# Products over 96 channels split into stacks of 128, 128 and 32 rows, in a cross-attention and feed-forward kernel

## The chip, the cores and the metric

The kernel runs on one core of one Trainium2 chip. The metric is device time in microseconds (us), the median of three runs: 694.62 us before the change (694.57 to 695.12). The core's engines are TensorE (PE, with its weight loads as PEld), VectorE (DVE), ScalarE (ACT), GpSimd (POOL) and SyncE (SP), which here issues all transfers.

## The reference

For each of 64 batches there are 128 tokens of 128 channels (`x`) and a context of 77 keys of 96 channels (`ctx_768`). All is float32.

```
x = x + cross_attention(layernorm(x), ctx, Wq, Wk, Wv, Wo, bo)      # 16 heads of 64
x = x + ffn(layernorm(x), w_gate, w_up, w_down)                     # hidden size 512

cross_attention:  q = x @ Wq;  k = ctx @ Wk;  v = ctx @ Wv           # Wk, Wv: 96 x 1024
                  attn = softmax(q k^T / 8) per head
                  out = (attn v over all heads) @ Wo + bo
ffn:              silu(q8(x) @ t(w_gate)) * (q8(x) @ t(w_up)), then q8(.) @ t(w_down)
                  q8: rounded to 8 bits per row;  t: weights rounded to -1, 0, 1 times a scale
```

## The kernel before

The keys' and queries' weights are folded: for each head, A = Wq Wk^T / 8 (made once, kept transposed as `at`), and G = A ctx^T, 128 channels by 77 keys, so that the scores of a head are layernorm(x) G. In the same way the values' and output weights are folded into W' = Wv Wo (`wp`), and V = ctx W' is 77 keys by 128 channels for each head. The product of probabilities and V, summed over heads, is then directly the attention's output.

TensorE reads these operands in a reduced float32 form (fp32r), so G, V and the scores are made of three products each: the leading part times the leading part, and both cross terms with the rest (hi times hi, hi times lo, lo times hi). For G (`make_g`, lines 912 to 917) and V (`make_v`, lines 972 to 989) each of the three sums over 96 channels, that is 96 rows of the array.

Batches are taken one at a time in 64 steps, and four more steps drain the pipeline. G is made for groups of four batches (308 columns), one head at a time, four heads in each step for the group after (`make_next_g`, lines 945 to 953); all go through one PSUM bank, `g_ps`. V is made for eight batches in 20 fills of 4 heads by up to 128 keys (512 columns), three or two fills a step, all in bank `v_ps` after the first 15; V goes to memory and comes back as `vp` in the layout of the projection. A step also holds the scores (9 matmuls, L1059 to L1063), ten transposes of the batch before's probabilities (L1021), the projection (L1037, 10 products, each recorded twice), and the feed-forward part of batches two to four steps back (transposes L1073 and L1084, gate L1109, up L1118, down L1092). ACT copies results out of PSUM (G twice: L494 the leading part and L518 in full; V: L526), DVE does the softmax's maxima, shifts and sums and the normalisations, POOL subtracts for the rest of G (L412) and scales the probabilities (L419).

Each engine has its own program. Its order is written by hand in a function `step`, which is called for every step: a sequence of calls such as `make_scores()`, `make_next_g(0)`, `transpose_p(0)`. Engines wait for each other by counting semaphores; an engine that waits holds all that stands behind it. Steps in which `i == 0` also do the setup: loading and folding the weights (`make_a`, L927; `make_wp`, L970, both products over 64 rows), the first 16 heads of G through four banks, and the ternary weights. A head's rest at setup is subtracted by DVE (L654 for `at`, L788 for `wp`, L662 for the first G).

Of the kernel before, what the change touches and what calls it, by code (L numbers as in the profile page):

```python
# [5 lines left out]
F32 = mybir.dt.float32  # L6
# [21 lines left out]
S_HEADS = (6, 6, 4)  # L28

# [68 lines left out]
def build(nc, x_d, ctx_d, wq_d, wk_d, wv_d, wo_d, bo_d, wf_d, vp_d, out_d):  # L98
    with ExitStack() as stack:
# [11 lines left out]
        wp_hi = sb("wp_hi", [CTX_DIM, HEADS, DIM], F32R)  # L111
        wp_lo = sb("wp_lo", [CTX_DIM, HEADS, DIM], F32R)
# [59 lines left out]
        wk_raw, wv_raw = (vst.rearrange("p a n -> p (a n)")[:, n * 8 * CTX_DIM:(n + 1) * 8 * CTX_DIM]  # L172
                          .rearrange("p (h d) -> p h d", d=CTX_DIM) for n in range(2))
# [107 lines left out]
        def _(sp):  # L281
# [3 lines left out]
            def load_ctx(g, p):  # L285
                sp.dma_start(ctx_in[:, p, :], ctx_d[:, bass.ds(g * GCOLS, GCOLS)]).then_inc(ctx_loaded[p], 16)
# [11 lines left out]
            def load_v(i, j, turn):  # L298
# [3 lines left out]
                if i >= 2:  # L302
                    sp.wait_ge(y_ready, i - 1)
                else:
                    sp.wait_ge(wp_ready, HC)
# [22 lines left out]
            def step(i, j, g, turn):  # L328
# [3 lines left out]
                if k == 0 and next_group(i) and next_group(i + GROUP):  # L332
                    sp.wait_ge(xb_done, g + 1)
                    load_x(g + 2, p)
                    sp.wait_ge(ctx_split, g + 1)
# [18 lines left out]
        def _(pool):  # L354
# [35 lines left out]
            def ctx_lo_part(g, p):  # L390
                cols = slice(p * GCOLS, (p + 1) * GCOLS)
                pool.wait_ge(ctx_hi_done, g + 1)
                pool.tensor_tensor(ctx_lo[:, cols], ctx_in[:, p, :], ctx_hi[:, cols].bitcast(F32), ALU.subtract)\
                    .then_inc(ctx_split, 1)
# [9 lines left out]
            def step(i, j, g, turn):  # L404
# [51 lines left out]
                hidden_scale()  # L456
                split_next_g(2)
                probabilities(0, 0, 12)
                split_next_g(3)
                probabilities(1, 12, HEADS)  # L460
                if next_group(i):
# [8 lines left out]
                    elif k == 3:  # L470
                        if i >= GROUP:
                            pool.wait_ge(y_added, i - 3)
                        add_bias(1 - p)

# [3 lines left out]
        def _(act):  # L478
            def ctx_hi_part(g, p, loads):
                act.wait_ge(ctx_loaded[p], loads * 16)  # L480
                act.activation(ctx_hi[:, p * GCOLS:(p + 1) * GCOLS], ctx_in[:, p, :], ACT.Copy).then_inc(ctx_hi_done, 1)
# [5 lines left out]
            def lead_at(c):  # L487
                act.wait_ge(a_ready, c + 1)
                act.activation(at_hi[:, c * HC:(c + 1) * HC, :], SETUP[c][0:CTX_DIM, :]
                               .rearrange("p (h d) -> p h d", h=HC), ACT.Copy, scale=SCALE).then_inc(at_hi_done, 1)  # L490
# [10 lines left out]
            def step(i, j, g, turn):  # L501
# [35 lines left out]
                def lead_wp(c):  # L537
                    act.wait_ge(wp_ready, c + 1)
                    act.activation(wp_hi[:, c * HC:(c + 1) * HC, :], SETUP[c][0:CTX_DIM, :]
                                   .rearrange("p (h d) -> p h d", h=HC), ACT.Copy).then_inc(wp_hi_done, 1)  # L540
# [36 lines left out]
                if i == 0:  # L577
                    ctx_hi_part(0, 0, 1)
# [4 lines left out]
                if i == 0:  # L583
                    first_g(0, 4)
                if i == 0:
                    lead_at(2)
                if i == 0:
                    lead_at(3)
                if i == 0:
                    first_g(4, 8)  # L590
                if i == 0:
                    lead_wp(0)
                if i == 0:
                    first_g(8, 12)
                if i == 0:
                    lead_wp(1)
                if i == 0:
                    xt_lead(0, SETUP[3][:, 0:TOKENS], 0)
                if i == 0:
                    first_g(12, 16)  # L600
                if i == 0:
                    ctx_hi_part(1, 1, 1)
                if i == 0:
                    lead_wp(2)
                if i == 0:
                    lead_wp(3)
                copy_early(0)
                copy_early(1)
                copy_early(2)
                copy_ht()  # L610
                copy_early(3)
                copy_next_g(0)
                copy_early(4)
                copy_pt(0)
                copy_pt(1)
                copy_next_g(1)
# [582 lines left out]
```

## Time and profile before

| | |
|---|---|
| median of three runs | 694.62 us |
| the profiled execution | 695.58 us |
| its span, first to last instruction | 693.8 us |
| busy: PE, PEld | 655.3 us (94%), 568.4 us (82%) |
| busy: DVE, ACT, POOL | 635.1 (92%), 554.9 (80%), 508.4 us (73%) |
| mean granted clock of TensorE | 0.978 |
| DMA | 94.68 MB, 136 GB/s, 52.6% of the 16 engines' time |

Busy time is time in which an engine had an instruction under way. For PE the end of a matmul is modelled, and consecutive matmuls overlap in the records: one that is recorded with 0.30 us may be followed by the next after 0.14 us. So the distance between starts, not the recorded length, is what a matmul takes of a full engine. The granted clock is a share of full speed: 1.00 is 2.4 GHz and 0.50 is 1.2 GHz.

### The profile page before, as it was taken

The page shows a single profiled execution, that of the slowest core. Times are in us where ns is not written, and L with a number is a line of the kernel's source. Part 1 is how long each engine was busy: PE and PEld are TensorE (multiplying, and loading weights), DVE is VectorE, ACT ScalarE, POOL GpSimd, SP SyncE. Part 2 cuts the span into 40 slices and gives each one's busy share as a digit, 9 for nine tenths or more (in the row PEclk, how much of TensorE's full clock was granted, in tenths as well). Part 3 has the DMA queues.
Part 4 walks back from the last instruction along what each step waited for, and adds up shares of the span by engine and source line. Part 5 has one row for each costly group of instructions (what it writes and reads, how often), then busy time and mean ns, then how long its engine had stood idle before and what let it go on. Part 6 is the DMA issues. An engine that isn't in the chain of part 4 may idle for free.

```text
span 693.8 us, 14868 instructions
## 1 busy us (share of the span) xinstructions
PE 655.3 (94%) x4539; PEld 568.4 (82%) x4602; DVE 635.1 (92%) x1697; ACT 554.9 (80%) x1322; POOL 508.4 (73%) x794
## 2 busy tenths in 40 slices
PE   8899999999999999999999999999999999999873
PEld 7688888888888888888888888888888888888662
DVE  5759999999999999999999999999999999999984
ACT  5768888888888888888888889888888988898643
POOL 3368778788778878877877887787788778777440
PEclk9889999999999999999999999999999999999985
DMA  6465546555365645546565554656456564556410
GB/s 200 134 144 131 148 132 166 129 155 147 96 170 133 170 125 136 140 121 169 132 159 125 143 155 110 170 133 155 127 129 154 127 169 132 125 136 154 108 53 15
DMA packets 169999, 94.68 MB, mean 136 GB/s; under 512 B 5569, under 2 KB 165185, under 8 KB 169921
## 3 DMA queue, kind: packets, MB, share of 16 engines
q1 hardware_dynamic: 169920, 93.73, 52.6%
q8 instruction: 38, 0.62, 0.4%
q14 instruction: 41, 0.33, 0.2%
HBM read 49.14 MB, written 44.56 MB: 135 GB/s over the span
## 4 chain that ended last, share of the span: by engine, by line
PE 54%; DVE 21%; POOL 13%; issue 7%; ACT 3%; DMA 1%; DVEq 0%; another core or an unknown queue 0%; SPq 0%; POOLq 0%; ACTq 0%
PE score_ps L1037 11%; PE free_ps L1021 6%; POOL prob L419 5%; PE score_ps L1059 4%; PE score_ps L1063 4%; DVE prob L774 4%; PE g_ps L915 4%; POOL g_lo L412 4%; PE score_ps L1060 4%; PE v_ps L987 3%; PE v_ps L988 3%; PE v_ps L989 3%; PE g_ps L917 3%; PE g_ps L916 3%; DVE rowsum L778 3%
## 5 line engine op out<-in xcount | busy, mean ns | idle before, releaser
L412 POOL TENSOR_TENSOR g_lo<-g_full,g_hi 128x308 fp32r<-128x308 f32 x240 | 191.3, 797 | 58.5 <-ACT g_full L518 57.1
L419 POOL TENSOR_TENSOR prob<-prob,rowrcp 128x924 f32<-128x924 f32 (+1 forms) x128 | 162.2, 1268 | 12.0 <-DVE rowrcp L783 12.0
L1037 PE MATMUL score_ps<-vp,prob_t 128*128 128x128 f32 (+1 forms) x1280 | 155.5, 277 | 1.9 <-DVE prob L774 1.9
L1037 PEld LDWEIGHTS score_ps<-vp,prob_t 128*128 128x128 f32 (+1 forms) x1280 | 149.9, 194 | 2.7 <-DVE prob L774 2.7
L494 ACT ACTIVATE g_hi<-g_ps 128x308 fp32r<-128x308 f32 x244 | 106.6, 437 | 11.3 <-PE g_ps L917 5.2
L518 ACT ACTIVATE g_full<-g_ps 128x308 f32<-128x308 f32 x240 | 106.1, 442 | 0.0
L561 ACT ACTIVATE ht<-free_ps 128x512 bf16<-128x512 bf16 x64 | 38.2, 597 | 83.6 <-PE free_ps L1084 83.6
L767 DVE TENSOR_REDUCE rowmax<-score_ps 128x12 f32<-128x924 f32 (+1 forms) x128 | 96.0, 792 | 9.2 <-PE score_ps L1063 9.1
L778 DVE TENSOR_REDUCE rowsum<-prob 128x12 f32<-128x924 f32 (+1 forms) x128 | 95.3, 783 | 8.0 <-ACT prob L546 8.0
L774 DVE TENSOR_TENSOR prob<-score_ps,rowmax 128x924 f32<-128x924 f32 (+1 forms) x128 | 100.8, 789 | 0.0
L526 ACT ACTIVATE vst<-v_ps 122x512 f32<-122x512 f32 (+1 forms) x151 | 94.2, 624 | 7.7 <-PE v_ps L989 7.6
L915 PE MATMUL g_ps<-ctx_hi,at_hi 96*128 96x308 f32 x244 | 96.2, 394 | 3.6 <-ACT g_full L518 3.0
L510 ACT ACTIVATE prob_t<-free_ps 128x512 f32<-128x512 f32 (+1 forms) x192 | 96.1, 535 | 4.0 <-PE free_ps L1021 3.8
L1021 PE MATMUL free_ps<-ident,prob 128*128 128x128 f32 (+1 forms) x640 | 95.2, 280 | 2.4 <-POOL prob L419 1.3
L546 ACT ACTIVATE prob<-prob 128x924 f32<-128x924 f32 (+1 forms) x128 | 96.1, 751 | 1.4 <-DVE prob L774 1.2
L1021 PEld LDWEIGHTS free_ps<-ident,prob 128*128 128x128 f32 (+1 forms) x640 | 70.7, 140 | 18.8 <-issue 5.8
L1059 PE MATMUL score_ps<-g_hi,xt_hi 128*128 128x462 f32 (+1 forms) x192 | 72.1, 375 | 6.3 <-DVE xt_lo L649 6.2
L987 PE MATMUL v_ps<-wp_hi,ctx_hi 96*122 96x512 f32 (+1 forms) x151 | 74.8, 495 | 0.1
L916 PE MATMUL g_ps<-ctx_lo,at_hi 96*128 96x308 f32 x244 | 74.6, 306 | 0.0
L917 PE MATMUL g_ps<-ctx_hi,at_lo 96*128 96x308 f32 x244 | 74.1, 304 | 0.0
L1063 PE MATMUL score_ps<-g_lo,xt_hi 128*128 128x462 f32 (+1 forms) x192 | 69.1, 360 | 0.1
L1060 PE MATMUL score_ps<-g_hi,xt_lo 128*128 128x462 f32 (+1 forms) x192 | 67.3, 351 | 0.0
(117 smaller groups left out, 1449.1 us busy)
## 6 DMA issues: line engine op xcount, KB each, us to landing
vp<-vp_dram SPq DMA_DIRECT2D x64, 576.0 KB, 5.2
vp_dram<-vst SPq DMA_DIRECT2D x64, 308.0 KB
vp_dram<-vst SPq DMA_DIRECT2D x32, 256.0 KB
vp_dram<-vst SPq DMA_DIRECT2D x32, 180.0 KB
x_in<-x_dram SPq DMA_DIRECT2D x16, 256.0 KB, 4.8
vp_dram<-vst SPq DMA_DIRECT2D x32, 128.0 KB
out_dram<-out_sb SPq DMA_DIRECT2D x16, 256.0 KB, 4.7
vp<-vp_dram SPq DMA_DIRECT2D x64, 40.0 KB, 5.2
```

Of the source, the lines that this page charges most:

```text
L412: pool.tensor_tensor(lo, g_full[:, n % 2, :].rearrange("p (b k) -> p b k", b=GROUP), hi.bitcast(F32), ALU.subtract).then_inc(g_split, 1)
L419: pool.tensor_tensor(part, part, rowrcp[:, j % 2, h0:h1].unsqueeze(2) .broadcast_to([128, h1 - h0, KEYS]), ALU.mult).then_inc(p_ready, 1)
L494: act.activation(g_hi[:, p, :, h * KEYS:(h + 1) * KEYS], bank_[:, 0:GCOLS] .rearrange("p (b k) -> p b k", b=GROUP), ACT.Copy).then_inc(g_h ...
L510: act.activation(prob_t[:, c0:c1, :], PT_BANK[n][:, 0:(c1 - c0) * TOKENS] .rearrange("p (c t) -> p c t", t=TOKENS), ACT.Copy).then_inc(pt_ ...
L518: act.activation(g_full[:, n % 2, :], g_ps[:, 0:GCOLS], ACT.Copy).then_inc(g_copied, 1)
L774: dve.tensor_tensor(pr, ps, mx_b, ALU.subtract).then_inc(s_shifted, 1)
L778: dve.tensor_reduce(out=rowsum[:, q, h0:h1], in_=prob[:, q, h0:h1, :], axis=AX.X, op=ALU.add).then_inc(sum_done, 1)
L915: pe.matmul(out, at_hi[:, h, :], hi, start=True, stop=False)
L1021: last = pe.transpose(PT_BANK[n][0:P_ROWS[c], (c - c0) * TOKENS:(c - c0 + 1) * TOKENS], prob[:, 1 - q, :, :].rearrange("p h k -> p (h k)") ...
L1037: last = pe.matmul(y_ps, prob_t[0:P_ROWS[c], c, :], vp[0:P_ROWS[c], s, c, :], start=(c == 0), stop=(c == P_CHUNKS - 1))
L1059: pe.matmul(out, xt_hi[:, q, :], hi, start=True, stop=False)
L1063: last = pe.matmul(out, xt_hi[:, q, :], lo, start=False, stop=True)
```

## The change

The three products over 96 channels are laid out anew. The sum over channels and over the three cross terms has 3 x 96 = 288 rows. They are put into two stacks of 128 rows (`STACK_1`, `STACK_2`) and one of 32 (`STACK_3`). Stack 1 holds the leading parts of all 96 channels and, of the context, the rest of channels 0 to 31; stack 2 the leading parts of channels 32 to 95 and 0 to 63 against rests; the last 32 rows are the rest of channels 64 to 95. The context is loaded three times in this layout (`ctx_in`, 128 rows by 3 by 308), and copied into `ctx_st` with one ACT instruction. `low3` holds the 32-row weights: for G in rows 0 to 31 (even heads) and 32 to 63 (odd heads), for V in rows 64 to 95.

A G is now `g_main` (two matmuls of 128 rows) and `g_rest` (one of 32), a V `v_main` and `v_rest`. In the first 16 heads two heads' rests follow each other in two banks. In the loop, `make_next(n)` issues `g_main`, `v_main` (where there is a fill), then `g_rest` and `v_rest`. The loop's G has the same single bank `g_ps` as before. The folded weights are made in both stacks, so `make_a` and `make_wp` issue twice the matmuls. Besides, the order of calls in `step` is written anew on PE, ACT, DVE and POOL.

```diff
+STACK_1 = [*range(CTX_DIM), *range(32)]
+STACK_2 = [*range(32, CTX_DIM), *range(64)]
+STACK_3 = [*range(64, CTX_DIM)] * 4
+WRAPPED = STACK_1 + [*range(32, 64)]
...
-        at_hi = sb("at_hi", [CTX_DIM, HEADS, DIM], F32R)
-        at_lo = sb("at_lo", [CTX_DIM, HEADS, DIM], F32R)
+        at1 = sb("at1", [128, HEADS, DIM], F32R)
+        at2 = sb("at2", [128, HEADS, DIM], F32R)
...
+        low3 = sb("low3", [128, HEADS, DIM], F32R)
+        at3, wp3 = low3[0:64, 0:HEADS // 2, :], low3[64:96, :, :]
...
-        ctx_in = sb("ctx_in", [CTX_DIM, 2, GCOLS])
-        ctx_hi = sb("ctx_hi", [CTX_DIM, 2 * GCOLS], F32R)
-        ctx_lo = sb("ctx_lo", [CTX_DIM, 2 * GCOLS], F32R)
+        ctx_in = sb("ctx_in", [128, 2, 3, GCOLS])
+        ctx_st = sb("ctx_st", [128, 3, 2 * GCOLS], F32R)
...
POOL, rest of the context
-                pool.tensor_tensor(ctx_lo[:, cols], ctx_in[:, p, :], ctx_hi[:, cols].bitcast(F32), ALU.subtract)\
-                    .then_inc(ctx_split, 1)
+                for n, rows in ((0, slice(96, 128)), (1, slice(0, 64))):
+                    rest = ctx_st[rows, n, cols]
+                    pool.tensor_tensor(rest, ctx_in[rows, p, n, :], rest.bitcast(F32), ALU.subtract)\
+                        .then_inc(ctx_split, 1)
...
ACT, folded weights (the same for wp)
+                for n, at in enumerate((at1, at2)):
+                    act.wait_ge(a_ready, c // 2 * 4 + n * 2 + c % 2 + 1)
+                    act.activation(at[:, hs, :], SETUP[n * 2 + c % 2].rearrange("p (h d) -> p h d", h=HC), ACT.Copy,
+                                   scale=SCALE).then_inc(at_hi_done, 1)
...
DVE, folded weights
+                for odd in range(2):
+                    dve.scalar_tensor_tensor(at3[odd * 32:(odd + 1) * 32, c * 2:(c + 1) * 2, :], lead[:, odd::2, :],
+                                             SCALE, at1[64:96, c * HC + odd:(c + 1) * HC:2, :].bitcast(F32),
+                                             ALU.mult, ALU.subtract).then_inc(at_split, 1)
+                dve.wait_ge(at_hi_done, 2 * c + 2)
+                rest = at2[64:128, hs, :]
+                dve.scalar_tensor_tensor(rest, SETUP[2 + c % 2].rearrange("p (h d) -> p h d", h=HC)[64:128], SCALE,
+                                         rest.bitcast(F32), ALU.mult, ALU.subtract).then_inc(at_split, 1)
...
PE
-                pe.matmul(out, at_hi[:, h, :], hi, start=True, stop=False)
-                pe.matmul(out, at_hi[:, h, :], lo, start=False, stop=False)
-                pe.matmul(out, at_lo[:, h, :], hi, start=False, stop=True).then_inc(g_ready, 1)
+            def g_main(bank_, p, h):
+                out, cols = bank_[:, 0:GCOLS], slice(p * GCOLS, (p + 1) * GCOLS)
+                pe.matmul(out, at1[:, h, :], ctx_st[:, 0, cols], start=True, stop=False)
+                pe.matmul(out, at2[:, h, :], ctx_st[:, 1, cols], start=False, stop=False)
+
+            def g_rest(bank_, p, h):
+                rows = slice(h % 2 * 32, (h % 2 + 1) * 32)
+                pe.matmul(bank_[:, 0:GCOLS], at3[rows, h // 2, :], ctx_st[rows, 2, p * GCOLS:(p + 1) * GCOLS],
+                          start=False, stop=True).then_inc(g_ready, 1)
...
+                def v_rest(f, tv):
+                    c, n = f // HC, f % HC
+                    pe.matmul(SETUP[v_bank(tv * V_FILLS + f)][0:V_CUTS[c + 1] - V_CUTS[c], :],
+                              ctx_st[64:96, 0, V_CUTS[c]:V_CUTS[c + 1]],
+                              wp3[:, n * HC:(n + 1) * HC, :].rearrange("p h d -> p (h d)"),
+                              start=False, stop=True).then_inc(v_ready, 1)
+
+                def make_next(n):
+                    next_g_main(n)
+                    if n < len(fills):
+                        v_main(*fills[n])
+                    next_g_rest(n)
+                    if n < len(fills):
+                        v_rest(*fills[n])
...
-                make_next_g(0)
                 transpose_h()
-                make_v(*fills[0]) if fills else None
+                make_next(0)
                 transpose_p(0)
                 transpose_p(1)
-                make_next_g(1)
+                make_next(1)
                 transpose_p(2)
                 project()
-                make_next_g(2)
                 transpose_x2()
+                make_next(2)
                 transpose_next_x()
-                make_v(*fills[1]) if fills else None
+                make_up()
+                make_gate()
                 make_down()
-                make_gate()
-                make_next_g(3)
-                make_up()
-                make_v(*fills[2]) if len(fills) > 2 else None
+                make_next(3)
```

On TensorE, a step of the loop from the end of its scores, before (L915 to L917 are the three products of a G, L987 to L989 those of a V, L1084 transposes of the hidden layer, L1021 of the probabilities):

```order
L915 MATMUL g_ps<-ctx_hi,at_hi 128x308
L916 MATMUL g_ps<-ctx_lo,at_hi 128x308
L917 MATMUL g_ps<-ctx_hi,at_lo 128x308
L1084 MATMUL free_ps<-ident_bf,hw 128x128 x4
L987 MATMUL v_ps<-wp_hi,ctx_hi 122x512
L988 MATMUL v_ps<-wp_lo,ctx_hi 122x512
L989 MATMUL v_ps<-wp_hi,ctx_lo 122x512
L1021 MATMUL free_ps<-ident,prob 128x128 x8
L915 MATMUL g_ps<-ctx_hi,at_hi 128x308
L916 MATMUL g_ps<-ctx_lo,at_hi 128x308
L917 MATMUL g_ps<-ctx_hi,at_lo 128x308
L1021 MATMUL free_ps<-ident,prob 128x128
```

In the changed kernel (L950 and L951 are `g_main`, L1036 `v_main`, L955 `g_rest`, L1042 `v_rest`, L1150 and L1087 the transposes):

```order
L1150 MATMUL free_ps<-ident_bf,hw 128x128 x4
L950 MATMUL g_ps<-ctx_st,at 128x308
L951 MATMUL g_ps<-ctx_st,at 128x308
L1036 MATMUL v_ps<-wp,ctx_st 122x512 x2
L955 MATMUL g_ps<-ctx_st,low 128x308
L1042 MATMUL v_ps<-low,ctx_st 122x512
L1087 MATMUL free_ps<-ident,prob 128x128 x8
L950 MATMUL g_ps<-ctx_st,at 128x308
L951 MATMUL g_ps<-ctx_st,at 128x308
L1036 MATMUL v_ps<-wp,ctx_st 122x512 x2
L955 MATMUL g_ps<-ctx_st,low 128x308
L1042 MATMUL v_ps<-low,ctx_st 122x512
```

The third product of each G and V has moved behind the first two of both; a G and a V that were apart now stand together, and the second fill of V comes after one G, eight transposes and another G's first two products.

On ACT, the same part of a step before (L494 and L518 copy G, L561 is the transposed hidden layer, L510 the transposed probabilities, L546 the exponentials, L526 a fill of V):

```order
L561 ACTIVATE ht<-free_ps 128x512
L494 ACTIVATE g_hi<-g_ps 128x4x77
L518 ACTIVATE g_full<-g_ps 128x308
L510 ACTIVATE prob_t<-free_ps 128x512 x2
L494 ACTIVATE g_hi<-g_ps 128x4x77
L518 ACTIVATE g_full<-g_ps 128x308
L510 ACTIVATE prob_t<-free_ps 128x256
L546 ACTIVATE prob<-prob 128x924
L526 ACTIVATE vst<-v_ps 122x512
L546 ACTIVATE prob<-prob 128x308
L494 ACTIVATE g_hi<-g_ps 128x4x77
L518 ACTIVATE g_full<-g_ps 128x308
```

And in the changed kernel (L518 and L542 copy G, L550 a fill of V, L587 the hidden layer, L534 the probabilities, L572 the exponentials):

```order
L587 ACTIVATE ht<-free_ps 128x512
L518 ACTIVATE g_hi<-g_ps 128x4x77
L542 ACTIVATE g_full<-g_ps 128x308
L550 ACTIVATE vst<-v_ps 122x512
L534 ACTIVATE prob_t<-free_ps 128x512 x2
L572 ACTIVATE prob<-prob 128x924
L534 ACTIVATE prob_t<-free_ps 128x256
L518 ACTIVATE g_hi<-g_ps 128x4x77
L542 ACTIVATE g_full<-g_ps 128x308
L550 ACTIVATE vst<-v_ps 122x512
L572 ACTIVATE prob<-prob 128x308
```

The first fill of V is now copied right behind the first G, the second one behind the second G.

## Rows read from the trace of the kernel before

**Rows 1.** The page: the chain that ended last, by engine.

```profile
PE 54%; DVE 21%; POOL 13%; issue 7%; ACT 3%; DMA 1%; DVEq 0%; another core or an unknown queue 0%; SPq 0%; POOLq 0%; ACTq 0%
```

**Rows 2.** Busy time of each engine from 150 to 650 us, granted clock, DMA.

```profile
150.00:650.00 500.00, 487.55 (x3432) 425.39 (x3481) 477.65 (x1277) 420.20 (x1014) 394.36 (x613) 1.00 0.56 142
```

**Rows 3.** DVE's timeline: start us, us, engine, line, operation; scores' maximum, steps 16 and 56.

```profile
190.18 1.12 DVE L767 TENSOR_REDUCE rowmax<-score_ps 128x12 f32<-128x924 f32 x1
...
596.43 1.11 DVE L767 TENSOR_REDUCE rowmax<-score_ps 128x12 f32<-128x924 f32 x1
```

**Rows 4.** PE's timeline over two steps, same columns.

```profile
300.62 0.37 PE L1060 MATMUL score_ps<-g_hi,xt_lo 128*128 128x462 f32 x1
...
303.47 1.04 PE L1021 MATMUL free_ps<-ident,prob 128*128 128x128 f32 x8
...
304.49 0.31 PE L916 MATMUL g_ps<-ctx_lo,at_hi 96*128 96x308 f32 x1
304.63 0.30 PE L917 MATMUL g_ps<-ctx_hi,at_lo 96*128 96x308 f32 x1
...
308.26 0.39 PE L988 MATMUL v_ps<-wp_lo,ctx_hi 96*122 96x512 f32 x1
308.49 0.40 PE L989 MATMUL v_ps<-wp_hi,ctx_lo 96*122 96x512 f32 x1
...
310.76 0.37 PE L1060 MATMUL score_ps<-g_hi,xt_lo 128*128 128x462 f32 x1
...
320.34 0.37 PE L1060 MATMUL score_ps<-g_hi,xt_lo 128*128 128x462 f32 x1
```

**Rows 5.** Timeline of all engines in the setup, around the second L970 block.

```profile
17.88 1.33 DVE L662 TENSOR_TENSOR g_lo<-score_ps,g_hi 128x308 fp32r<-128x308 f32 x3
17.93 0.30 PE L917 MATMUL score_ps<-ctx_hi,at_lo 96*128 96x308 f32 x1
18.15 0.16 PEld L970 LDWEIGHTS free_ps<-vp,vst 64*96 64x96 f32 x1 [0.18 <-issue]
18.15 0.35 PE L970 MATMUL free_ps<-vp,vst 64*96 64x128 f32 x1
...
18.34 0.27 PE L970 MATMUL free_ps<-vp,vst 64*96 64x128 f32 x1
...
18.35 0.27 PE L970 MATMUL v_ps<-vp,vst 64*96 64x128 f32 x1
...
19.00 0.27 PE L970 MATMUL free_ps<-vp,vst 64*96 64x128 f32 x1
...
19.32 0.19 PEld L1059 LDWEIGHTS score_ps<-g_hi,xt_hi 128*128 128x128 f32 x1 [0.26 <-issue]
```

**Rows 6.** Timelines of PEld and DVE in the setup, at the first L970 block's end.

```profile
13.50 0.19 PEld L915 LDWEIGHTS g_ps<-ctx_hi,at_hi 96*128 96x128 f32 x1 [0.23 <-issue]
...
12.92 0.47 DVE L662 TENSOR_TENSOR g_lo<-g_ps,g_hi 128x308 fp32r<-128x308 f32 x1
```

**Rows 7.** ACT's timeline in a step: the copies of G and V.

```profile
303.43 0.43 ACT L494 ACTIVATE g_hi<-g_ps 128x308 fp32r<-128x308 f32 x1
...
304.11 1.09 ACT L510 ACTIVATE prob_t<-free_ps 128x512 f32<-128x512 f32 x2
...
306.82 0.63 ACT L526 ACTIVATE vst<-v_ps 122x512 f32<-122x512 f32 x1
```

**Rows 8.** Groups by line (form, count, busy us, mean ns), 150 to 650 us; the context's transfer.

```profile
L546 ACT ACTIVATE prob<-prob 128x924 f32<-128x924 f32 x50 | 50.3, 1006 | 0.4 <-DVE prob L774 0.4
...
ctx_in<-ctx_dram SPq DMA_DIRECT2D x16, 115.5 KB, 4.6
```

**Rows 9.** Groups by line in the setup, 0 to 30 us.

```profile
L489 ACT ACTIVATE at_hi<-free_ps 96x512 fp32r<-96x512 f32 x3 | 1.7, 587 | 0.5 <-PE free_ps L927 0.5
...
L788 DVE TENSOR_TENSOR wp_lo<-free_ps,wp_hi 96x512 fp32r<-96x512 f32 x3 | 2.0, 680 | 0.1
```

More of the change, by code:

```diff
@@ L473, in step @@
                         add_bias(1 - p)
+                hidden_scale()
             steps(step)
@@ L812, in step @@
                     split_at(0)
+                if hidden:
+                    h_silu()
                 if i == 0:
@@ L845, in step @@
                 if i == 0:
-                    ternary_weights(0)
-                if second:
-                    x2_mean()
+                    first_g(8, 12)
+                if i == 0:
+                    first_g(12, 16)
                 if hidden:
@@ L884, in step @@
                     s_sum(0, 0, 12)
-                if i == 0:
-                    stats_pair(1, 1, 1, 2)
+                if scores:
+                    s_reciprocal(0, 0, 12)
+                add_y()
+                if hidden:
+                    h_scale()
                 if scores:
                     s_sum(1, 12, HEADS)
-                if scores:
-                    s_reciprocal(0, 0, 12)
+                if k in (1, 2) and next_group(i) and next_group(i + GROUP):
+                    stats_pair(g + 2, p, turn + 2, 2 * k - 2)
                 if hidden:
                     h_round()
-                add_y()
                 if has_next(i):
@@ L963, in make_wp, with v_main @@
                         pe.wait_ge(wo_loaded, 16)
-                        pe.wait_ge(at_split, 2)
+                        pe.wait_ge(at_split, 3 * HC)
                     else:
-                        pe.wait_ge(at_split, 3)
+                        pe.wait_ge(wp_split, 4)
+                    if n == 1:
                         pe.wait_ge(xt_split, 1)
-                    for n in range(HC):
+                    for m in range(HC):
                         for c in (c0, c0 + 1):
-                            last = pe.matmul(SETUP[c][0:CTX_DIM, n * DIM:(n + 1) * DIM], half_rows(wv_raw, c, n),
-                                             half_rows(wo_raw, c, n), start=True, stop=True)
-                            if n == HC - 1:
+                            last = pe.matmul(SETUP[n * 2 + c % 2][:, m * DIM:(m + 1) * DIM],
+                                             half_rows(wv_raw, c, m)[:, n * 32:n * 32 + 128], half_rows(wo_raw, c, m),
+                                             start=True, stop=True)
+                            if m == HC - 1:
                                 last.then_inc(wp_ready, 1)
-                def make_v(f, tv):
+                def v_main(f, tv):
                     c, n = f // HC, f % HC
-                    rows = V_CUTS[c + 1] - V_CUTS[c]
                     if n == 0 and c in (0, 2):
-                        pe.wait_ge(ctx_split, tv * 2 + (1 if c == 0 else 2))
+                        pe.wait_ge(ctx_split, 2 * (tv * 2 + (1 if c == 0 else 2)))
                     if v_bank_free(tv * V_FILLS + f) >= 1:
```

244 lines of the change are left out of this document (131 added, 113 removed).

## The prediction, made before the changed kernel was run

> **What bounds the kernel now.** I read the page's busy shares first, then the chain that ended last, then the middle of the run as one stretch, then TensorE's timeline over two steps. The reader is to see two engines close to full. The chain gives PE 54% and DVE 21% [rows 1]. From 150 to 650 us PE is busy 487.6, DVE 477.7, ACT 420.2 and POOL 394.4 us of 500, at a granted clock of 1.00, which is 2.4 GHz [rows 2]. The first reduction over the scores starts at 190.18 us in step 16 and at 596.43 us in step 56 [rows 3]: 406.25 us for 40 steps, 10.16 us a step.
>
> TensorE's own need is a little less. From the second score product of one step to that of the next it is 10.14 us in a step with three fills of V (300.62 to 310.76) and 9.58 us in one with two (to 320.34) [rows 4], a mean of 9.86: a slack of 0.30 us a step over the run, which goes to DVE's longer steps. DVE is busy 0.955 of 10.16, or 9.70 us. So PE may take 0.3 us more for nothing; what it saves DVE gives back only up to 0.46 us; what it takes beyond the slack is paid in every step.
>
> **The products.** A product over 96 channels was three matmuls and is three still: two of 128 rows, one of 32. A matmul of G starts 0.14 us after the one ahead (304.49, 304.63), one of V 0.23 us (308.26, 308.49) [rows 4]: 0.45 ns a column in both. The columns stay as they are, so splitting by rows alone saves nothing. The saving is where two 32-row products run side by side. The order of the changed kernel puts the last product of a G beside that of a V, in rows 0 to 31 or 32 to 63 and rows 64 to 95. That such pairs do run together is in the setup: L970 starts in two banks at 18.34 and 18.35 us, and the next pair 0.11 us on [rows 5]. The shorter one then costs nothing: 0.14 us for each V fill, 2.5 fills a step: 0.36 us saved.
>
> **What a change of row size costs.** Each step now goes from 128-row to 32-row products and back four times. The trace before has such changes only in the setup, between 96-row and 64-row products. Entry: L917 at 17.93 us would let the next matmul stream 0.14 us later; the weight load of L970 comes at 18.15, and its matmul is recorded at 18.15 with 0.35 us instead of 0.27, so it streams from 18.23: 0.16 us late. The setup has two such entries, with the same distance. Exit: the last L970 starts at 19.00, the weights of the first score product are loaded only at 19.32 [rows 5]. If that load takes the 0.11 us of the pace, 0.32 us are lost. But that product also waits for DVE's L662, which ends at 19.21, and the other exit (weights at 13.50) for one that ends at 13.39 [rows 5, 6]. So the exit costs between 0 and 0.32 us. I take 0.21, the entry's 0.16 and a little more, toward the end that the row shows. A round trip is 0.37 us, bounds 0.16 and 0.48, below that only if 32-row products behave otherwise than 64-row ones. Four of them: 1.48 us a step.
>
> The Trainium skill, TensorEngine Tiling (Array Packing), section Tiling Modes, says that changing the tiling mode, not just the tile, drains the engine. By that rule the toll stands at both ends of each group, and the sum is the forecast's; by the exit's row alone, with DVE's wait taken for all of it, the sum is the first rival's. The entry's late weight load agrees with the rule; the exit cannot be told here.
>
> **Waits that the new order adds.** The fills of V all use one bank, and the second now follows the first closely: behind the first pair stand only eight transposes (1.04 us recorded from 303.47 [rows 4], less the last one's length of some 0.27 and with its pace of 0.11: 0.88) and two products of G (0.28) before the V product that waits for the bank. PE waits with it, and with PE the transposes and the projection behind it. ACT has to copy G twice and then V: 0.68 us for G's two copies from start to start (303.43 to 304.11) and 0.63 us for V [rows 7], 1.3 us, and about 0.2 us from a product's stream to its result (0.30 us recorded, 0.14 us its pace, and the semaphore). With an exit of 0.21, PE is there after 1.37, ACT after about 1.5: 0.15 us. The last G of a step waits in the same way for the copies of the third: one transpose (0.11 us), up and gate (512 columns like V, 0.23 us each), four products of down (at most 0.11 us each) and the exit are 0.99 to 1.2 us against 0.9: up to 0.1 us where ACT comes late. Together 0.2 us, between 0 and 0.6.
>
> **Edits at nothing.** ACT's copy of the context grows to 128x924 (nearest row: exp of that shape, 1006 ns [rows 8]), once in four steps: at most 0.25 us a step on an engine at 84%. POOL's subtraction for it becomes two, also once in four steps, on an engine at 79%. PE's longer step covers both; without it they would count up to 15 us each. The context's transfer, 115.5 KB and 4.6 us, becomes 462 KB, asked for a group ahead [rows 8]. DVE has the same instructions in another order; its 9.7 us lie inside a PE step of 11. POOL's order gives the probabilities earlier and the hidden layer's scale last, needed a step later.
>
> **Setup.** PE makes both stacks of the weights: 32 more pairs at 0.11 us, 3.5 us. ACT has eight more copies of 587 ns, DVE the work of eight more subtractions of 680 ns [rows 9], and two context copies grow by some 0.5 us each: about 5.5 us on each engine, some in gaps. The first loads grow too. I take 5 us, between 1 and 9.
>
> **Sum.** A step: 9.86 + 1.48 - 0.36 + 0.20 = 11.18 us, 1.02 us over 10.16; in 60 of the 68 steps G is made: 61 us. With 5 us of setup, 66 us on the profiled execution's own 695.6 us (span 693.8): 762. That execution lies 1 us above the median of 694.62 us: **761 us**.
>
> **Rivals.**
> - Half toll: only the entry costs, 0.16 us. A step is 9.86 + 0.64 - 0.36 + 0.2 = 10.34: 0.18 us more, 11 us, with the setup and less the 1 us 711 us. For it: both exits are explained by DVE. Against: a weight load is held back at the entry, and an exit is the same change.
> - No toll (not slower): 32-row products are loaded and started like the others. PE's step is 9.70 with the new waits, under the old period, and the new order lets DVE idle less. It can recover at most 0.46 us a step; at half, 14 us less, the setup added, 1 us off: 686 us. It decides from a round trip under 0.08 us. For it: side-by-side pairs exist. Against: the 0.16 us seen twice.
> - Full toll and no overlap: the change does not do what it says. In the loop no two heads of G stand side by side and G has the one bank g_ps; pairs of heads exist in the setup alone. If the G and V rests also ran one behind the other, and the exit were 0.32: 9.86 + 1.92 + 0.2 = 11.98, 109 us, in all 809 us. Against: the pairs of [rows 5].
>
> **How the numbers follow.** Forecast 0.56, half toll 0.17, no toll 0.16, full toll 0.11. A time within 0.2% of before (about what a measurement of this kernel tells from no change) is left 0.03, from the edges of the two cheap cases; faster 0.14, slower 0.83. The range takes in the half toll and most of the full one: 695 to 806 us, which leaves out the no-toll case and the tail above.
>
> **What would show it.** After: PE's first 32-row weight load should start about 0.08 us after the stream ahead has ended, and the first 128-row load behind a rest likewise; the rests of G and V start within 0.02 us of each other; the reductions over scores come 11.2 us apart; DVE's share falls to about 87% (9.7 of 11.2) with waits for PE. Wrong if weights of a rest are loaded while the matmul ahead still streams, if the period stays near 10.2, or if the waits before V's second fill exceed 0.6 us.

## The result: 773.3 us, 11.4% slower

The changed kernel takes 773.28 us (median of 4 runs, 772.12 to 773.54). The kernel before took 694.6 us in the same session (693.61 to 695.12). The ratio is 1.1135, 95% interval 1.1119 to 1.1152. The forecast was 761 us in a range of 695 to 806, with 0.83 on slower.

The page of the changed kernel: the span, the busy shares, the chain by engine, and the context's transfer.

```profile
span 770.3 us, 15055 instructions
...
PE 727.2 (94%) x4603; PEld 549.6 (71%) x4666; DVE 669.2 (87%) x1709; ACT 577.7 (75%) x1330; POOL 524.1 (68%) x810
...
PE 68%; DVE 12%; POOL 11%; issue 5%; ACT 2%; POOLq 0%; DVEq 0%
...
ctx_in<-ctx_dram SPq DMA_DIRECT2D x16, 462.0 KB, 5.5
```

The chain has moved to PE, from 54% to 68% [rows 1]. The transfer grew fourfold and lands 0.9 us later than before [rows 8]; nothing waits for it in the loop.

The same 500 us of the middle as in [rows 2] (span, PE, PEld, DVE, ACT, POOL busy with counts, granted clock, DMA share, GB/s):

```profile
150.00:650.00 500.00, 493.41 (x3125) 372.69 (x3170) 451.15 (x1170) 399.73 (x935) 374.91 (x573) 1.00 0.50 137
```

PE is busier (493.4 against 487.6 us) and does less: 3125 matmuls against 3432. Every other engine is less busy. So the work is the same and something on PE takes longer. The clock is 1.00 (2.4 GHz) in both. DVE's share is 90%, or 10.04 us a step; the forecast had 9.7 us and 87%.

The reduction over the scores on DVE (start, duration) dates the steps: step 0, step 16 and step 56 of the changed kernel, and behind them step 0 of the kernel before.

```profile
40.47 1.12 DVE L799 TENSOR_REDUCE rowmax<-score_ps 128x12 f32<-128x924 f32 x1 [1.74 <-PE score_ps L1129]
...
218.86 1.10 DVE L799 TENSOR_REDUCE rowmax<-score_ps 128x12 f32<-128x924 f32 x1
...
664.19 1.10 DVE L799 TENSOR_REDUCE rowmax<-score_ps 128x12 f32<-128x924 f32 x1
```

```profile
26.23 1.12 DVE L767 TENSOR_REDUCE rowmax<-score_ps 128x12 f32<-128x924 f32 x1
```

From 218.86 to 664.19 are 445.33 us for 40 steps, 11.13 us a step, against 10.16 [rows 3]. The span is 76.5 us longer: 14.2 us before the first reduction, 53.5 us more in steps 0 to 56 (14.4 in the first 16, 39.1 in the 40 behind), 4.8 us in the last group with G, 3.7 us in the last steps without G, and about 0.3 us behind. The 60 steps with G so add 58.3 us, forecast at 61, and the setup 14.2, forecast at 5.

**Where a step's time goes.** PE's timeline over one round trip (start, recorded duration, line, operation):

```profile
330.53 0.31 PE L951 MATMUL g_ps<-ctx_st,at 128*128 128x308 f32 x1
330.67 0.62 PE L1036 MATMUL v_ps<-wp,ctx_st 128*122 128x512 f32 x2
331.22 0.40 PE L955 MATMUL g_ps<-ctx_st,low 32*128 32x308 f32 x1
331.23 0.49 PE L1042 MATMUL v_ps<-low,ctx_st 32*122 32x512 f32 x1
331.65 1.09 PE L1087 MATMUL free_ps<-ident,prob 128*128 128x128 f32 x8
332.50 0.39 PE L950 MATMUL g_ps<-ctx_st,at 128*128 128x308 f32 x1
```

Three readings. First, the rests of G and V start 0.01 us apart (331.22 and 331.23): they do run side by side. Second, the entry: the two V products stream from 330.67 at 0.23 us each, so the rest could stream at 331.13; it is recorded at 331.22 with 0.40 instead of 0.30, so it streams from 331.32, 0.19 us late. Third, the exit: the V rest streams 0.23 us, to about 331.56; eight transposes at 0.11 us end at 332.58, where L950 streams (332.50, with 0.39 instead of 0.31), so the first of them streamed from 331.70: 0.14 us late. The round trip costs 0.33 us. The waits of the two weight loads, of V's bank, and of DVE for the norm, from 200 to 600 us (sum, times, longest):

```profile
PEld g_ps L955 <- issue: 42.9, 144, 0.4
...
DVE x2n L763 <- POOL rstd L450: 10.3, 9, 1.2
...
PEld v_ps L1036 <- ACT vst L550: 6.3, 35, 0.2
```

The weight load of a rest waits 0.30 us each time for "issue", not for a semaphore: that is the change of row size. The wait for V's bank is 0.18 us once a step; the forecast had 0.15.

### The profile page after: what moved, and what is told of

Same layout as the page of the kernel before. It is cut to its first block, busy times and chain, and to the rows that moved or that the text cites. A ratio compares the mean times of both kernels' runs of the same rounds, so it can differ in the third digit from the quotient of the medians.

```text
span 770.3 us, 15055 instructions
## 1 busy us (share of the span) xinstructions
PE 727.2 (94%) x4603; PEld 549.6 (71%) x4666; DVE 669.2 (87%) x1709; ACT 577.7 (75%) x1330; POOL 524.1 (68%) x810
## 4 chain that ended last, share of the span: by engine, by line
PE 68%; DVE 12%; POOL 11%; issue 5%; ACT 2%; POOLq 0%; DVEq 0%
PE score_ps L1103 14%; PE free_ps L1087 9%; PE v_ps L1036 8%; PE g_ps L955 7%; PE score_ps L1125 5%; PE g_ps L950 4%; PE score_ps L1129 4%; PE score_ps L1126 4%; POOL g_lo L433 3%; PE g_ps L951 3%; DVE rowsum L810 3%; POOL ctx_st L413 3%; POOL xn L394 2%; DVE x2n L763 2%; PE free_ps L1175 2%
## 5 line engine op out<-in xcount | busy, mean ns | idle before, releaser
L433 POOL TENSOR_TENSOR g_lo<-g_full,g_hi 128x308 fp32r<-128x308 f32 x240 | 195.7, 815 | 113.9 <-ACT g_full L542 108.6
L518 ACT ACTIVATE g_hi<-g_ps 128x308 fp32r<-128x308 f32 x244 | 107.8, 442 | 88.8 <-PE g_ps L955 87.3
L440 POOL TENSOR_TENSOR prob<-prob,rowrcp 128x924 f32<-128x924 f32 (+1 forms) x128 | 155.7, 1217 | 17.1 <-DVE rowrcp L815 17.1
L542 ACT ACTIVATE g_full<-g_ps 128x308 f32<-128x308 f32 x240 | 105.2, 438 | 0.0
L810 DVE TENSOR_REDUCE rowsum<-prob 128x12 f32<-128x924 f32 (+1 forms) x128 | 100.2, 783 | 3.6 <-ACT prob L572 2.5
L1036 PE MATMUL v_ps<-wp,ctx_st 128*122 128x512 f32 (+1 forms) x302 | 101.0, 416 | 0.3 <-DVE wp L824 0.3
L572 ACT ACTIVATE prob<-prob 128x924 f32<-128x924 f32 (+1 forms) x128 | 98.2, 767 | 3.2 <-DVE prob L806 3.2
L1087 PE MATMUL free_ps<-ident,prob 128*128 128x128 f32 (+1 forms) x640 | 97.8, 284 | 1.1 <-ACT prob_t L534 0.9
L950 PE MATMUL g_ps<-ctx_st,at 128*128 128x308 f32 x244 | 96.3, 395 | 2.6 <-ACT g_full L542 2.1
L955 PE MATMUL g_ps<-ctx_st,low 32*128 32x308 f32 x244 | 98.1, 402 | 0.0
L534 ACT ACTIVATE prob_t<-free_ps 128x512 f32<-128x512 f32 (+1 forms) x192 | 97.5, 554 | 0.2 <-PE free_ps L1087 0.2
L550 ACT ACTIVATE vst<-v_ps 122x512 f32<-122x512 f32 (+1 forms) x151 | 95.2, 631 | 1.4 <-PE v_ps L1042 1.4
L955 PEld LDWEIGHTS g_ps<-ctx_st,low 32*128 32x128 f32 x244 | 44.2, 181 | 72.8 <-issue 72.8
L806 DVE TENSOR_TENSOR prob<-score_ps,rowmax 128x924 f32<-128x924 f32 (+1 forms) x128 | 95.6, 787 | 0.0
L1087 PEld LDWEIGHTS free_ps<-ident,prob 128*128 128x128 f32 (+1 forms) x640 | 66.1, 138 | 31.1 <-ACT prob_t L534 15.8
L1125 PE MATMUL score_ps<-g_hi,xt_hi 128*128 128x462 f32 (+1 forms) x192 | 74.0, 386 | 9.1 <-DVE xt_lo L675 9.1
L951 PE MATMUL g_ps<-ctx_st,at 128*128 128x308 f32 x244 | 74.3, 305 | 0.0
L1042 PE MATMUL v_ps<-low,ctx_st 32*122 32x512 f32 (+1 forms) x151 | 73.9, 490 | 0.0
```

Source lines behind the costliest of these rows:

```text
L433: pool.tensor_tensor(lo, g_full[:, n % 2, :].rearrange("p (b k) -> p b k", b=GROUP), hi.bitcast(F32), ALU.subtract).then_inc(g_split, 1)
L440: pool.tensor_tensor(part, part, rowrcp[:, j % 2, h0:h1].unsqueeze(2) .broadcast_to([128, h1 - h0, KEYS]), ALU.mult).then_inc(p_ready, 1)
L518: act.activation(g_hi[:, p, :, h * KEYS:(h + 1) * KEYS], bank_[:, 0:GCOLS] .rearrange("p (b k) -> p b k", b=GROUP), ACT.Copy).then_inc(g_h ...
L542: act.activation(g_full[:, n % 2, :], g_ps[:, 0:GCOLS], ACT.Copy).then_inc(g_copied, 1)
L810: dve.tensor_reduce(out=rowsum[:, q, h0:h1], in_=prob[:, q, h0:h1, :], axis=AX.X, op=ALU.add).then_inc(sum_done, 1)
L950: pe.matmul(out, at1[:, h, :], ctx_st[:, 0, cols], start=True, stop=False)
```

## The experiments

All times stand beside the kernel before on the same chip.

### More round trips, and none side by side

Two edits of the changed kernel. In the first, G's rest is taken from rows 64 to 95, those of V's rest:

```diff
-                        g_rest(g_ps, 1 - p, k * GH + n)
+                        pe.matmul(g_ps[:, 0:GCOLS], low3[64:96, k * GH + n, :],
+                                  ctx_st[64:96, 2, (1 - p) * GCOLS:(2 - p) * GCOLS],
+                                  start=False, stop=True).then_inc(g_ready, 1)
```

> The changed kernel, but the third product of G reads rows 64 to 95, the same as V's (wrong operands for it). As many changes of row size, but no two products side by side. If the overlap saves what I said, 0.14 us for each of 2.5 fills, the step is 0.36 us longer: 21 us, 794 us. If the pairs did not really run together, or PE had the time to spare, 773 to 778 us.

Measured: 782.19 us, ratio 1.1263 (1.1244 to 1.1282); a step of 11.27 us, 0.14 more. PE's timeline:

```profile
331.18 0.40 PE L1007 MATMUL g_ps<-ctx_st,low 32*128 32x308 f32 x1
331.43 0.39 PE L1044 MATMUL v_ps<-low,ctx_st 32*122 32x512 f32 x1
331.74 0.33 PE L946 MATMUL score_ps<-ident,xn 128*128 128x128 f32 x1
```

The rests start 0.25 us apart and stream one behind the other. From G's rest to the next full-row product it is 0.56 us here and 0.43 above: at the spot 0.13 us are lost each time, some 0.33 us a step for 2.5 pairs. Only 0.14 reach the period. The overlap is real, and 0.2 us of it are taken back by waits that grow when PE is quicker: the wait for V's bank, 6.3 us from 200 to 600 us in the changed kernel, is below 2 us in this run, and PE's wait ahead of the scores (L1125 there, L1127 here) is 2.0 us where it was 3.5.

In the second, V's first products stand behind G's rest instead of ahead of it, so that each rest is a trip of its own, 6.5 a step:

```diff
-                    if n < len(fills):
-                        v_main(*fills[n])
                     next_g_rest(n)
                     if n < len(fills):
+                        v_main(*fills[n])
                         v_rest(*fills[n])
```

> The changed kernel, but each third product stands right behind the first two of its own G or V: 6.5 round trips a step instead of 4, and no overlap. Toll theory: 2.5 x 0.33 + 0.36 = 1.19 us a step more, 71 us, less what V's bank waits give back because a G and its copies are ready earlier (0.2 us a step): 832 to 844 us. If a change of row size cost nothing by itself: 773 to 795 us.

Measured: 833.73 us, ratio 1.1991 (1.1963 to 1.2018), a step of 12.15 us: within the forecast of the toll theory. Against the first edit, where rests also share nothing, 2.5 more trips cost 0.88 us: 0.35 a trip, beside 0.33 read from the timeline. In the timeline the toll stands once for each rest:

```profile
330.24 0.72 PE L1036 MATMUL v_ps<-wp,ctx_st 128*128 128x512 f32 x2
330.90 0.49 PE L1042 MATMUL v_ps<-low,ctx_st 32*128 32x512 f32 x1
331.32 1.09 PE L1086 MATMUL free_ps<-ident,prob 128*128 128x128 f32 x8
332.17 0.39 PE L950 MATMUL g_ps<-ctx_st,at 128*128 128x308 f32 x1
332.39 0.30 PE L951 MATMUL g_ps<-ctx_st,at 128*128 128x308 f32 x1
332.63 0.41 PE L955 MATMUL g_ps<-ctx_st,low 32*128 32x308 f32 x1
332.96 0.74 PE L1036 MATMUL v_ps<-wp,ctx_st 128*128 128x512 f32 x2
333.63 0.50 PE L1042 MATMUL v_ps<-low,ctx_st 32*128 32x512 f32 x1
```

The Trainium skill, TensorEngine Tiling (Array Packing), section Tiling Modes, says that a change of the tiling mode drains TensorE. The runs agree, at both ends: 0.19 us in, 0.14 us out.

### No round trip

The changed kernel with the third products of the loop over all 128 rows of a stack, in place of the 32 rows:

```diff
-                        g_rest(g_ps, 1 - p, k * GH + n)
+                        pe.matmul(g_ps[:, 0:GCOLS], at1[:, k * GH + n, :],
+                                  ctx_st[:, 1, (1 - p) * GCOLS:(2 - p) * GCOLS],
+                                  start=False, stop=True).then_inc(g_ready, 1)
...
-                              ctx_st[64:96, 0, V_CUTS[c]:V_CUTS[c + 1]],
-                              wp3[:, n * HC:(n + 1) * HC, :].rearrange("p h d -> p (h d)"),
+                              ctx_st[:, 0, V_CUTS[c]:V_CUTS[c + 1]],
+                              wp2[:, n * HC:(n + 1) * HC, :].rearrange("p h d -> p (h d)"),
```

> The changed kernel, but in the loop the third product of each G and V goes over all 128 rows, with other operands (the part over 32 rows is left out of the result). No change of row size is left in the loop, and no side by side. Toll theory: four round trips of 0.33 us (0.19 at the entry, 0.14 at the exit, read from the changed kernel's timeline) fall away, 0.36 us of overlap is lost: 0.96 us less a step, as far as DVE allows (its 9.7 us): 712 to 725 us. Order theory: the overlap is lost and nothing won, 773 to 795 us.

Measured: 738.0 us, ratio 1.0622 (1.0585 to 1.066), between the two forecasts and in neither. Setup, orders and shapes are those of the changed kernel, and still 35.3 us go. The step is 10.59 us, 0.55 less, although no rest is side by side. The steps read 10.25, 10.39, 10.19 and 11.52: three of four are near the old period, and one in four is not. So the toll is not all: another 0.43 us a step stays, most of it in that one step (next but one experiment). What makes up the rest of it is open.

### The toll put into the kernel before

The kernel before with the third product of each G of the loop over 64 of its 96 rows:

```diff
-                        make_g(g_ps, 1 - p, k * GH + n)
+                        out = g_ps[:, 0:GCOLS]
+                        hi, lo = (t[:, (1 - p) * GCOLS:(2 - p) * GCOLS] for t in (ctx_hi, ctx_lo))
+                        pe.matmul(out, at_hi[:, k * GH + n, :], hi, start=True, stop=False)
+                        pe.matmul(out, at_hi[:, k * GH + n, :], lo, start=False, stop=False)
+                        pe.matmul(out, at_lo[0:64, k * GH + n, :], hi[0:64], start=False, stop=True).then_inc(g_ready, 1)
```

> The kernel before, but in the loop the third product of each G goes over the first 64 of the 96 rows (the other 32 channels of that term are left out). Nothing else of the change is in it: only four round trips to another row size in each step. Toll theory: 4 x 0.33 us on PE's 9.86 us is 11.18 us a step, 1.0 us more than before: 752 to 762 us. If the toll belongs to products of 32 rows, or is hidden by the slack: 695 to 705 us.

Measured: 741.81 us, ratio 1.0673 (1.0653 to 1.0694). One operand a third shorter costs 47 us. PE's timeline:

```profile
301.70 0.30 PE L960 MATMUL g_ps<-ctx_hi,at_hi 96*128 96x308 f32 x1
301.85 0.30 PE L961 MATMUL g_ps<-ctx_lo,at_hi 96*128 96x308 f32 x1
302.07 0.40 PE L962 MATMUL g_ps<-ctx_hi,at_lo 64*128 64x308 f32 x1
302.41 0.40 PE L1088 MATMUL free_ps<-ident_bf,hw 128*128 128x128 bf16 x4
```

L962 could stream at 301.99 and does at 302.17 (0.10 us longer on record): 0.18 us, the entry of the 32-row rests. The step grows by 0.74 us, to 10.90, less than the 1.0 us looked for, and the time stays 10 us short of 752. A toll that stands ahead of a wait isn't paid twice; how much of each trip fell on such places is not shown.

### POOL's second subtraction

The changed kernel with the two subtractions of the context one column wide from the third group on:

```diff
                     rest, whole = ctx_st[rows, n, cols], ctx_in[rows, p, n, :]
+                    if g >= 2:
+                        rest, whole = rest[:, 0:1], whole[:, 0:1]
                     pool.tensor_tensor(rest, whole, rest.bitcast(F32), ALU.subtract)\
```

> The changed kernel, but from the third group on POOL's two subtractions for the context's rest take one column instead of 308 (the rest of those groups' context is left out of the result). Every fourth step of the changed kernel takes 11.83 us where the other step with three fills takes 11.25. If POOL's 1.75 us for the two subtractions make that difference (DVE then waits for POOL's L450): 14 x 0.58 = 8 us less, 764 to 766 us. If PE alone sets the period: 772 to 774 us.

Measured: 768.8 us, ratio 1.1065 (1.1034 to 1.1097), between the two forecasts. The changed kernel's steps go 10.71, 11.24, 10.76, 11.83 (means of ten groups). The long one falls to 11.24 without the subtractions, a gain of 0.6 us; the first of four grows from 10.71 to 10.99, for a reason that stays open, so 0.075 us a step on average are left of it. The path shows in the changed kernel, in a step that took 11.82 us; first POOL, then DVE:

```profile
208.92 1.77 POOL L413 TENSOR_TENSOR ctx_st<-ctx_in,ctx_st 32x308 fp32r<-32x308 f32 x2
210.76 0.19 POOL L471 TENSOR_TENSOR ddeq<-wdeq,hstep 128x1 f32<-128x1 f32 x1
210.90 0.19 POOL L447 TENSOR_TENSOR rstd<-mv,eps 128x1 f32<-128x1 f32 x1
211.17 0.55 POOL L450 TENSOR_TENSOR rstd<-rstd,minus_half 128x1 f32<-128x1 f32 x1
...
211.76 0.80 DVE L763 TENSOR_SCALAR x2n<-x,mv,rstd 128x128 f32<-128x128 f32 x1 [1.15 <-POOL rstd L450]
```

Two subtractions over 32 and 64 rows take 1.77 us together, 0.84 each on average; one over 96 rows took 0.84 as well. Behind them stands the reciprocal root that DVE needs for its norm, and DVE waits 1.15 us with all that is queued there. The chain of work that ended last leaves PE only in this step: from 203.8 to 217.2 us it runs over ACT, POOL (both subtractions) and DVE, and from there to 248 us it stays on PE. In the run without round trips it was the same step that was long (11.52).

### The orders alone

The kernel before, its three products over 96 channels kept, with the changed kernel's order of calls. First on all four engines. This is PE's core; ACT, DVE and POOL have theirs from the diff of the change:

```diff
                 make_early(4)
-                make_next_g(0)
+                make_scores()
                 transpose_h()
-                make_v(*fills[0]) if fills else None
+                make_next_g(0)
+                if 0 < len(fills):
+                    make_v(*fills[0])
                 transpose_p(0)
                 transpose_p(1)
                 make_next_g(1)
+                if 1 < len(fills):
+                    make_v(*fills[1])
...
```

> The kernel before with the changed kernel's order of calls on PE, ACT, DVE and POOL; the products over 96 channels stay three of 96 rows, in the places where the changed kernel has them. Toll theory (the changes of row size cost, the order little): PE needs 9.86 us a step and up to 0.2 us of waits for the banks, so about 10.2 us a step and 695 to 710 us in all. Order theory (the new order makes the loop longer by itself; in the changed kernel the last steps without any G take 10.12 us, before 8.90 us): 0.9 to 1.2 us a step, 750 to 770 us.

Measured: 703.05 us, ratio 1.0121 (1.0095 to 1.0147). The step in the loop is 10.16 us, as before. Of the 5.9 us between the two profiled spans (699.7 and 693.8), 2.6 are in the setup, 1.4 in the last group with G and 4.7 where no G is made any more: there a step takes 10.1 to 11.1 us where it took 8.8 to 9.1. The first 56 steps give 1.7 us back, the end behind the last step 1.1. The setup ran at half clock from 11.5 to 18.3 us, that of the kernel before at full clock throughout.

Then POOL's order alone:

```diff
                 split_next_g(1)
-                hidden_scale()
-                split_next_g(2)
                 probabilities(0, 0, 12)
+                split_next_g(2)
                 split_next_g(3)
...
+                hidden_scale()
```

> The kernel before with the changed kernel's order on POOL alone (probabilities of 12 heads ahead of the third G, the hidden layer's scale last). If POOL's order is neutral, as I took it: 693 to 697 us. If it is what makes all steps of the run with the new orders take 10.12 us, those without any G too: about 700 us.

Measured: 716.06 us, ratio 1.0308 (1.0292 to 1.0323): two moved calls cost 21 us, 0.40 a step. In POOL's timeline the probabilities wait for DVE's row sums, with two subtractions of G behind them; below, the sum of this wait from 200 to 600 us, which was 4.7 us in the kernel before:

```profile
305.82 0.79 POOL L412 TENSOR_TENSOR g_lo<-g_full,g_hi 128x308 fp32r<-128x308 f32 x1
308.31 1.84 POOL L419 TENSOR_TENSOR prob<-prob,rowrcp 128x924 f32<-128x924 f32 x1 [1.70 <-DVE rowrcp L783]
310.12 1.54 POOL L412 TENSOR_TENSOR g_lo<-g_full,g_hi 128x308 fp32r<-128x308 f32 x2
...
POOL prob L419 <- DVE rowrcp L783: 51.2, 38, 1.7
```

Then the reverse: all new orders but POOL's, in the kernel before and in the changed one (the diff is the one above, its signs turned):

> The kernel before with the new orders of TensorE, VectorE and ScalarE, POOL keeping its own; three products over 96 channels throughout. The new order of all four engines cost 8.4 us (703.05), the new order of POOL alone 21.4 us (716.06). Theory A (the POOL order costs only where it meets the old order of the others: POOL then waits for the row sums of the third head group with two subtractions of G queued behind it; with the new orders of the others these row sums come in time): taking POOL's new order away changes little, 698 to 704 us. Theory B (POOL's order is bad by itself and the other three orders are better than the old ones): 680 to 690 us, faster than the kernel before. Under both the setup's 2.5 us and the longer last steps without G (10.12 instead of 8.8 us) stay, unless POOL's order made them.

> The changed kernel whole, but with POOL's order of before. POOL is busy 75% there and TensorE sets the step, so under theory A (order neutral once TensorE is the bound) the step stays at 11.1 us and the time at 770 to 776. Under theory B (POOL's order costs in itself) the step falls by 0.1 to 0.4 us: 749 to 767 us.

Measured: 723.02 us (ratio 1.0406, 1.0381 to 1.0431) and 790.59 us (1.1396, 1.1352 to 1.1441). Both theories fall. With the new orders of the others POOL's new order saves 20.0 us in the kernel before and 17.3 us in the changed one; with the old orders it costs 21.4 us. In the 723 us kernel the waits from 200 to 600 us:

```profile
POOL g_lo L412 <- ACT g_full L518: 60.4, 57, 1.5
...
PE score_ps L1063 <- POOL g_lo L412: 6.9, 9, 0.8
```

In the kernel with all four new orders POOL's wait for ACT's copies of G is 29.5 us in the same stretch. POOL now waits on ACT at one place and is late for PE at another. An order is good or bad only with the three others, even where PE is nearly full: in the changed kernel, with PE busy 493 of 500 us, POOL's order is worth 0.32 us a step (11.45 against 11.13).

### One stack in the setup

The changed kernel makes only the first stack of the folded weights and takes it for both, in the setup and in every G and V:

```diff
-                for n, at in enumerate((at1, at2)):
-                    act.wait_ge(a_ready, c // 2 * 4 + n * 2 + c % 2 + 1)
+                for n, at in enumerate((at1,)):
+                    act.wait_ge(a_ready, c + 1)
...
-                    make_a(0, 1)
...
-                    make_wp(0, 1)
```

> The changed kernel, but only the first stack of the folded weights is made, and used in the second's place (wrong operands in the second product); the four chunks have a bank each again, so PE does not wait in the setup for DVE's subtractions. The loads stay as large as in the changed kernel. If the setup's extra 14.5 us come from the second stack's copies, subtractions and its bank waits: the first reduction over scores starts 8 to 11 us earlier than the changed kernel's 40.7 us, and the time is 762 to 765 us. If the larger loads and the larger context copies make it: 771 to 773 us.

Measured: 777.03 us (769.78 to 779.08), ratio 1.1165 (1.111 to 1.1221). That is no gain that the interval shows, and neither forecast was met: the first reduction comes later, at 43.8 us, not 8 to 11 us earlier. Stretches of the setup (columns as above, the last three the granted clock, DMA share and GB/s):

```profile
10.00:20.00 10.00, 8.22 (x40) 5.73 (x39) 5.55 (x19) 2.93 (x8) 4.95 (x6) 0.67 0.47 185
20.00:30.00 10.00, 8.37 (x42) 5.85 (x40) 5.95 (x12) 5.70 (x14) 2.94 (x3) 0.50 0.23 73
30.00:41.00 11.00, 11.00 (x24) 5.53 (x24) 3.39 (x5) 3.87 (x8) 0.00 (x0) 0.50 0.19 50
```

PE waited 1.78 us ahead of 12.02 us for POOL's context; from 13.5 us the granted clock is at half (1.2 GHz), for 30.7 us. A product of 308 columns is then recorded with 0.46 us instead of 0.30. So 30 us of the setup ran at half speed, which can well have eaten what the missing work left. The test says nothing on the second stack's own price; that stays open. The four executions point to the clock: three with a mean granted clock of 0.962 to 0.966 took 776.9 to 779.1 us, the fourth, with 0.977, took 769.8 us.

## Why the prediction was right and wrong

**Right: PE's change of row size.** Its prediction of direction and mechanism held: 0.33 us a round trip against the 0.37 taken, 11.13 us a step against 11.18, and PE's waits where they were looked for. The half-toll rival falls by the exit's 0.14 us, no toll by the 0.19 and 0.14, full toll and no overlap by the pairs 0.01 us apart. Put together from measured terms the step is 9.86 + 4 x 0.33 - 0.36 + 0.20 = 11.02, and 0.075 for POOL's subtraction: 11.10, against 11.13. That the forecast came within 0.05 us is in part luck: the trips were taken 0.16 us too dear, which made up for the 0.075 that were left out and for what the sum still lacks. Nor does the toll alone make the step: all trips taken out of the changed kernel gave 0.55 us where the sum promises 0.96, and four trips put into the kernel before cost 0.74 where the toll's 1.32, less the slack of 0.30, is 1.0.

**The exit was cheaper than taken, the entry dearer.** 0.14 for 0.21 and 0.19 for 0.16. The exits in the setup of before were mixed with DVE's waits, and could only bound it.

**Missed: "Edits at nothing", POOL's subtraction.** The step said that PE's longer step covers both. The cover was counted over the mean step; the work falls in one step of four, ahead of a value that DVE waits for, and there it took 0.6 us. Two instructions over a part of the rows cost twice one over all.

**Missed: "Edits at nothing", the orders.** DVE's and POOL's orders were called neutral. In the loop all four new orders together are (10.16), but POOL's alone is worth +0.40 or -0.39 us a step, depending on the others; at the end, where PE has less to do, the last steps took 3.7 us that the forecast didn't have (4.7 us with the orders alone). Nor did DVE's 9.7 us stay: it is busy 10.04 us a step, with the same instructions. The scaling of the hidden layer to `hbuf` (L718 before, L750 after) takes 888 ns on average where it took 606, and 1004 with the orders alone. So that came with the order too; why it takes longer no run shows.

```profile
L718 DVE TENSOR_SCALAR hbuf<-hbuf,hscale 128x512 f32<-128x512 f32 x49 | 29.7, 606 | 0.0
```

```profile
L750 DVE TENSOR_SCALAR hbuf<-hbuf,hscale 128x512 f32<-128x512 f32 x45 | 40.0, 888 | 0.0
```

**Mis-sized: "Setup".** 14.2 us against 5 (1 to 9), the largest error: 9 of the 12 us by which the time was missed. (The loop came out 2.7 us under the forecast and the end 4.0 over; some 2 us lie between the profiled executions and the medians.) The 5 us summed the added work of each engine. But the two stacks of two chunks take all four banks of the setup, so PE stops until ACT and DVE have emptied them:

```profile
11.44 1.72 PE L968 MATMUL free_ps<-prob,vst 64*128 64x128 f32 x17 [3.13 <-DVE at L687]
...
25.23 1.89 PE L1020 MATMUL free_ps<-vp,prob_t 64*128 64x128 f32 x17 [2.61 <-DVE wp L824]
```

The second line is the same ahead of the second block of the value weights. From the changed kernel's waits, 0 to 41 us:

```profile
PE free_ps L968 <- DVE at L687: 3.1, 1, 3.1
...
PE free_ps L1020 <- DVE wp L824: 2.6, 1, 2.6
```

The first G starts at 14.65 us, and behind such idle times the clock is at half for 3.4 us from 12.0 and again from 25.7. These are the stretches of the changed kernel, and below them one of the kernel before:

```profile
10.00:20.00 10.00, 8.06 (x56) 6.43 (x56) 7.13 (x21) 4.43 (x9) 4.96 (x6) 0.83 0.47 187
20.00:30.00 10.00, 7.08 (x72) 6.21 (x72) 6.17 (x13) 6.53 (x14) 2.94 (x3) 0.83 0.04 11
```

```profile
10.00:20.00 10.00, 9.19 (x77) 8.13 (x76) 9.72 (x26) 9.16 (x23) 4.17 (x6) 1.00 0.32 109
```

Three parts can be named, but they overlap and don't add up to the 14.2 us. The two bank waits are 5.7 us in the trace; no run took them away without disturbing the clock. The orders alone lengthen the setup by 2.6 us, 6.8 us at half clock among it. And the changed kernel runs 6.8 us at half clock ahead of its first reduction, the kernel before none: that is at most 3.4 us of PE's work. How the rest falls to the added work no run here parted.

**The overlap's worth.** 0.36 us a step was taken; taking the pairs apart cost 0.14. The streams do save 0.13 us each, but PE wasn't alone in setting the step.

## What to carry to other kernels

Splitting a product into full-row parts and a short rest pays a toll for each change between row sizes, here 0.33 us against 0.14 us that the short product itself takes. A pair side by side gave 0.13 us back, so by these numbers, an estimate that no run tried, three such pairs behind one change are needed before it pays. A third of the rows by itself saves nothing: a product of 308 columns took 0.14 us of PE with 96 rows and 0.15 with 32 (331.18, streaming from 331.28, to 331.43). Work that comes once in several steps is set against the step in which it falls and against the value queued behind it, not against a mean. Instruction orders of several engines are one thing: they are moved and measured together.

## What was new in the hardware's behaviour

- Entry into 32-row products from 128 rows and into 64-row products from 96 cost the same (0.19 and 0.18 us).
- The granted clock fell to half behind short idle times of PE and stayed there for very unlike times: twice 3.4 us in the changed kernel's setup (behind 3.1 and 2.6 us idle), 6.8 us with the orders alone (behind 1.25), 10.2 us in the kernel before, from 28.8 us (in a wait of 1.9), and 30.7 us with one stack (behind 1.8), although PE was busy 82% to 100% of each stretch there.
- A subtraction on POOL by 308 columns took 0.84 us over 32, over 64 and over 96 rows alike (843, 840 and 837 ns on average from 150 to 650 us).
- One DVE instruction, `hbuf` by its scale over 128 by 512, took 606, 888 or 1004 ns on average in kernels that differ in order around it (L718 before, L750 in the changed kernel, L718 with the orders alone).
